# Spreads on 32-row strips in groups of three, with norm sums, shift and gate products moved off VectorE and the FFN bias moved off TensorE

## The edit

- `spread` uses the 32 rows that hold its value row, instead of 64, and the lists put up to three spreads beside each other. Neighbouring steps lie on different strips.
- The bias of the FFN was added by a matmul of its own (`two_rows` x `bias_rows`) in each output tile. Now GpSimd adds it to `x` before VectorE adds the product.
- Six of the sixteen layer norms get their sums from ScalarE (`row_sum`, `row_squares`) instead of VectorE's statistics. The first and the last norm are done in two halves.
- `shift` goes from VectorE to ScalarE (product) and GpSimd (sum). Six of eight gate products go from VectorE to ScalarE (`add_lnb`) and GpSimd (`times_gate`).
- The lists of all engines are in a new order.

```diff
@@ tensor
             def spread(m, i):
                 hf, dv = m // DV, 4 * STRIP[m % 4] + m // 4 % 4
-                rows = (LO, UP)[dv // 8]
+                rows = slice(32 * (dv // 4), 32 * (dv // 4) + 32)
...
-                nc.tensor.matmul(dst[:], two_rows[:], bias_rows[:], start=True, stop=False)
                 for c in range(CC):
...
-                    nc.tensor.matmul(dst[:], hi[:, c, t], wq[:, c, :], start=False, stop=False)
+                    nc.tensor.matmul(dst[:], hi[:, c, t], wq[:, c, :], start=(c == 0), stop=False)
...
-            project(1, 0, 0, (2, 3)); mix(2, 1, 0); spread(0, 0); mix(3, 0, 0); spread(1, 0); mix(3, 1, 0)
...
+            project(1, 0, 0, (2, 3)); mix(2, 1, 0); mix(3, 0, 0); spread(0, 0); spread(1, 0); spread(2, 0); mix(3, 1, 0)
...
@@ scalar
+            def row_sum(norm, tt, i):
...
+                activation(xh[:, tt, :], x[:, i * TT + tt, :], ACT.Identity, norm.sum_ready, accum_out=mv[:, tt, 0:1])
+
+            def row_squares(norm, tt, i):
...
+                activation(xh[:, tt, :], x[:, i * TT + tt, :], ACT.Square, norm.mv_ready, bias=sc[:, 1, tt:tt + 1], accum_out=mv[:, tt, 1:2])
...
+            def shift(c, i):
...
+                activation(xm[2][:, c, :], delta[:, c, :], ACT.Identity, xs_ready, scale=V["mu"][:, c:c + 1])
...
+            def add_lnb(hf, i):
+                act.wait_ge(on_ready.sem, on_ready.at(i, hf + 1))
+                activation(oc, oc, ACT.Identity, ob_ready, bias=V["lnb"][:, 0:1])
@@ vector
-            def shift(c, i):
...
-                stt(xm[2][:, c, :], delta[:, c, :], V["mu"][:, c:c + 1], xnT[:, c, 1:T + 1], ALU.mult, ALU.add, xx_ready)
...
             def add_f(norm, tt, i):
+                dve.wait_ge(norm.biased.sem, norm.biased.at(i, tt + 1))
                 add_out(norm, ("f_out", norm, tt, i), tt, i)
@@ gpsimd
+            def shift(c, i):
+                pool.wait_ge(xs_ready.sem, xs_ready.at(i, c + 1))
+                tensor_tensor(xm[2][:, c, :], xm[2][:, c, :], xnT[:, c, 1:T + 1], ALU.add, xx_ready)
+
+            def add_bias(norm, tt, i):
...
+                pool.wait_ge(norm.xh_ready.sem, norm.xh_ready.at(i, tt + 1))
+                tensor_tensor(x[:, i * TT + tt, :], x[:, i * TT + tt, :], bias_all[:], ALU.add, norm.biased)
+
+
+            def times_gate(hf, i):
+                g = sg[i % 2][:, hf, :]
+                pool.wait_ge(ob_ready.sem, ob_ready.at(i, hf + 1))
+                pool.wait_ge(sg_ready.sem, sg_ready.at(i, hf + 1))
+                tensor_tensor(g, oc, g, ALU.mult, og_ready)
```

More of the change, by code:

```diff
@@ L86, in hybrid_block @@
         minus4 = sb("minus4", [P, TT])
+        part = sb("part", [P, TT])
+        minus_part = sb("minus_part", [P, TT])
         var_scale = sb("var_scale", [P, TT])
@@ L189, in __init__ @@
                 self.x_added = signal(name + "_x_added", TT)
+                self.biased = signal(name + "_biased", TT)
+                self.sum_ready = signal(name + "_sum_ready", TT)
+                self.mean_ready = signal(name + "_mean_ready", 1)
+                self.half_step = signal(name + "_half_step", 4 if double else 3)
+                self.half_scale = signal(name + "_half_scale", 2)
         NA, NF1, NB, NF2 = Norm("a", False), Norm("f1", True), Norm("b", False), Norm("f2", True)
@@ L196, in hybrid_block, with sums_before, scale_done @@
                  (NF1, 3), (NB, 1), (NF2, 0), (NB, 2), (NF2, 1), (NB, 3), (NF2, 2), (NF2, 3)]
+        halved = [(NA, 0), (NF2, B - 1)]
+        by_sums = [(NA, 1), (NA, 2), (NA, 3), (NF1, 0), (NF1, 1), (NF1, 2)]
+        def sums_before(norm, i):
+            return sum(n is norm and row < i for n, row in by_sums)
+        def scale_done(norm, i):
+            return (norm.half_scale.sem, 2) if (norm, i) in halved else (norm.scale.sem, norm.scale.at(i - norm.first, 1))
         def norm_before(norm, i):
@@ L278, in hybrid_block @@
         scan_sum = psum[7]
[L279 to L286, removed]
+        N_VB = 3
+        vb = Order(psum[7 - N_VB:7])
+        front = Order(psum[0:7 - N_VB])
+        after_scan = [None] * N_VB + [(o_ready, B - 1, HF)]
+        for m in range(N_STEPS - N_VB, N_STEPS):
+            after_scan[((B - 1) * N_STEPS + m) % N_VB] = (state_ready, B - 1, m + 1)
+        late = Order(psum[7 - N_VB:7] + [scan_sum], after_scan)
         proj_no = {(MK, 0): 1, (MK, 1): 2, (MV, 0): 3, (MV, 1): 4, (MW, 0): 5, (MG, 0): 6, (MR, 0): 7, (MR, 1): 8}
@@ L619, in _ @@
[L619 to L622, removed]
@@ new lines, in _ @@
+            low_rank(1, 1, (0, 1)); spread(7, 0); spread(8, 0); spread(9, 0); head_sums(0, 0); low_rank(1, 1, (2, 3))
+            low_rank(0, 1, (0, 1)); spread(10, 0); spread(11, 0); bonus(1, 0); low_rank(0, 1, (2, 3)); mix(0, 0, 1)
+            head_sums(1, 0); spread(12, 0); spread(13, 0); spread(14, 0); mix(0, 1, 1); low_rank(2, 1, (0, 1))
+            low_rank(2, 1, (2, 3)); head_sums(2, 0); mix(1, 0, 1); spread(15, 0); spread(16, 0); spread(17, 0)
+            project(0, 0, 1, (0, 1)); project(0, 0, 1, (2, 3)); mix(1, 1, 1); head_sums(3, 0); spread(18, 0); spread(19, 0)
@@ new lines, in _ @@
+            mix(2, 0, 1); project(0, 1, 1, (0, 1)); mix(2, 1, 1); spread(20, 0); spread(21, 0); project(0, 1, 1, (2, 3))
+            project(1, 0, 1, (0, 1)); project(1, 0, 1, (2, 3)); mix(3, 0, 1); spread(22, 0); spread(23, 0); spread(24, 0)
+            mix(3, 1, 1); head_sums(4, 0); center(0, 0); project(1, 1, 1, (0, 1)); project(1, 1, 1, (2, 3)); mix(4, 0, 1)
+            variance(0, 0); spread(25, 0); spread(26, 0); spread(27, 0); mix(4, 1, 1); project_low(1, (0, 1))
+            project_low(1, (2, 3)); head_sums(5, 0); transpose_chunk(0, 2); transpose_chunk(1, 2); transpose_chunk(2, 2)
@@ new lines, in _ @@
+            head_sums(7, 2); spread(4, 3); spread(5, 3); project(4, 1, 3, (0, 1)); project(4, 1, 3, (2, 3))
+            unit_transposes(NF1, 0, 0, 0); spread(6, 3); center(1, 2); unit_transposes(NF1, 0, 1, 0); spread(7, 3); spread(8, 3)
+            spread(9, 3); bonus(0, 3); head_sums(0, 3); variance(1, 2); spread(10, 3); spread(11, 3); spread(12, 3)
+            unit_product(NF1, 0, 0); head_sums(1, 3); unit_product(NF1, 1, 0); unit_transposes(NF1, 1, 0, 0)
+            unit_transposes(NF1, 1, 1, 0); spread(13, 3); spread(14, 3); project_out(0, 2); project_out(1, 2); spread(15, 3)
@@ L738, in activation, with statistics_free @@
                 nc.scalar.activation(dst, src, func, **kw).then_inc(sig.sem, 1)
-            def split_bias():
-                act.wait_ge(consts_set, 5)
-                act.wait_ge(vecs_loaded, 16)
-                act.wait_ge(loaded, 16 * n_loads)
-                nc.scalar.activation(bias_rows[0:2, :], bias_raw, ACT.Copy).then_inc(split_hi, 1)
-                nc.scalar.activation(two_rows[:], two_raw, ACT.Copy).then_inc(split_hi, 1)
-            def normalise(norm, tt, i):
+            def statistics_free(norm, i):
+                before = norm_before(norm, i)
+                if before:
+                    act.wait_ge(*scale_done(*before))
+                    act.wait_ge(before[0].xT_psum.sem, before[0].xT_psum.at(before[1], CC))
+            def row_sum(norm, tt, i):
+                if tt == 0:
+                    statistics_free(norm, i)
+                    if norm is NA:
+                        act.wait_ge(x_loaded[i], 16)
+                    else:
+                        act.wait_ge(source[norm].x_added.sem, source[norm].x_added.at(i, TT))
+                activation(xh[:, tt, :], x[:, i * TT + tt, :], ACT.Identity, norm.sum_ready, accum_out=mv[:, tt, 0:1])
+            def row_squares(norm, tt, i):
+                if tt == 0:
+                    act.wait_ge(norm.mean_ready.sem, norm.mean_ready.at(i - norm.first, 1))
+                activation(xh[:, tt, :], x[:, i * TT + tt, :], ACT.Square, norm.mv_ready, bias=sc[:, 1, tt:tt + 1], accum_out=mv[:, tt, 1:2])
+            def normalise(norm, tt, i):
+                if (norm, i) in halved:
+                    if tt % 2 == 0:
+                        act.wait_ge(norm.half_scale.sem, tt // 2 + 1)
+                elif tt == 0:
+                    act.wait_ge(norm.scale.sem, norm.scale.at(i - norm.first, 1))
                 if tt == 0:
-                    act.wait_ge(norm.scale.sem, norm.scale.at(i, 1))
                     before = norm_before(norm, i)
@@ L758, in copy_xn @@
                 elif c == 0:
-                    act.wait_ge(consts_set, 5)
+                    act.wait_ge(consts_set, 4)
                 act.wait_ge(NA.xT_psum.sem, NA.xT_psum.at(i, c + 1))
                 activation(xnT[:, c, 1:T + 1], front.bank(("xT", c, i))[:], ACT.Copy, xn_ready)
+            def shift(c, i):
+                if i == 0 and c == 0:
+                    act.wait_ge(vecs_loaded, 16)
+                if i:
+                    act.wait_ge(proj_psum.sem, proj_psum.at(i - 1, proj_no[MG, 0]))
+                act.wait_ge(delta_ready.sem, delta_ready.at(i, c + 1))
```

(112 more changed lines are left out.)

617 lines of the change are left out of this document (291 added, 326 removed).

## The computation

```python
# recurrent attention (layer 1), on xn = layernorm(x)
delta = shifted(xn) - xn
lr = tanh((xn + delta * mu_x) @ Wx1)           # 5 low-rank parts
m_n = lr_n @ Wx2_n + x_bias_n                  # n = r, w, k, v, g
r, k, v = ((xn + delta * m_n) @ W_n for n in "rkv")
w = tanh((xn + delta * m_w) @ Ww_a) @ Ww_b + bw
g = tanh((xn + delta * m_g) @ Wg_a) @ Wg_b + bg
decay = exp(-exp(w))
for t in range(512):                           # per head
    o[t] = r[t] @ (S + bonus * outer(k[t], v[t]))
    S = decay[t] * S + outer(k[t], v[t])
o = headnorm(o) * ln_w + ln_b
x = x + (o * g * sigmoid(g)) @ Wo
# FFN (layers 2 and 4)
x = x + layernorm(layernorm(x), gamma, beta) @ ternary(weight).T + bias
# retention (layer 3)
x = x + (mish(xn @ wg.T) * groupnorm(((q @ k.T) * decay) @ v)) @ wo.T
```

## Where the time went without the edit

| | |
|---|---|
| median of 3 runs | 868.51 us (866.0 to 868.99) |
| profiled execution | 867.21 us, span 865.4 us |
| TensorE busy | 824.2 us (95%) |
| VectorE busy | 552.7 us (64%) |
| GpSimd busy | 487.3 us (56%) |
| ScalarE busy | 318.5 us (37%) |
| mean granted TensorE clock | 0.98 |

### One profiled run, no edit

How to read it: one execution, slowest core, us unless ns; L and a number is a source line. 1 busy time by engine, 2 the same in 40 slices (tenths; PEclk the granted TensorE clock), 3 DMA queues, 4 the chain that set the end, 5 groups by cost and what they waited for, 6 DMA issues and landing times. The chain is left out here.

```text
span 865.4 us, 9401 instructions
## 1 busy us (share of the span) xinstructions
PE 824.2 (95%) x3154; PEld 422.1 (49%) x3154; DVE 552.7 (64%) x851; ACT 318.5 (37%) x548; POOL 487.3 (56%) x617
## 2 busy tenths in 40 slices
PE   2899999999999999998998999999999999999996
PEld 1334333323333333342446776666665767476644
DVE  2678888878888898898964426534544455342651
ACT  3314403423033321572474255225342425224314
POOL 1485868758672796578844347333652454334722
PEclk9899999999999999996998999999999999999998
DMA  9210000000000000011104000000000200200002
GB/s 357 93 50 2 0 1 0 1 0 1 1 0 1 0 1 1 3 47 51 46 25 154 0 14 12 25 1 14 13 1 0 86 13 2 73 1 13 12 1 97
DMA packets 10929, 26.19 MB, mean 30 GB/s; under 512 B 1154, under 2 KB 2178, under 8 KB 10500
## 3 DMA queue, kind: packets, MB, share of 16 engines
q1 hardware_dynamic: 10884, 25.61, 8.4%
HBM read 21.41 MB, written 4.19 MB: 30 GB/s over the span
## 5 line engine op out<-in xcount | busy, mean ns | idle before, releaser
L1236 POOL TENSOR_TENSOR St<-St,rT 128x512 f32<-128x512 f32 x128 | 151.6, 1201 | 54.7 <-DVE St L1042 45.6
L1042 DVE TENSOR_TENSOR_SCAN St<-dT,bank 128x512 f32<-128x512 f32 x128 | 152.7, 1210 | 3.9 <-PE bank L480 1.8
L467 PE MATMUL bank<-vT,c_sel_row 64*128 64x512 f32 x256 | 118.5, 653 | 7.1 <-DVE St L1042 7.1
L1236 POOL TENSOR_TENSOR xm<-xm,xnT 128x512 f32<-128x512 f32 x80 | 94.0, 1194 | 44.3 <-DVE xm L963 44.3
L738 ACT ACTIVATE AT<-bank,c_shrink 128x512 f32<-128x512 f32 (+3 forms) x128 | 59.6, 531 | 143.8 <-PE bank L584 143.8
L960 DVE TENSOR_TENSOR bank<-bank,kT 128x512 f32<-128x512 f32 x128 | 86.5, 689 | 32.5 <-PE bank L467 31.8
L1236 POOL TENSOR_TENSOR AT<-AT,c_causal 128x128 f32<-128x128 f32 x128 | 66.1, 540 | 66.9 <-ACT AT L738 66.1
L960 DVE TENSOR_TENSOR x<-bank,x 128x512 f32<-128x512 f32 x64 | 43.6, 686 | 62.1 <-PE bank L528 43.5
L467 PEld LDWEIGHTS bank<-vT,c_sel_row 64*128 64x128 f32 x256 | 34.1, 190 | 76.4 <-issue 39.3
L963 DVE SCALAR_TENSOR_TENSOR xm<-bank,vecs,delta 128x512 f32<-128x512 f32 x80 | 57.9, 740 | 18.8 <-PE bank L417 18.8
L738 ACT ACTIVATE xh<-x,sc 128x512 f32<-128x512 f32 x64 | 50.3, 814 | 36.0 <-POOL sc L1236 35.0
(11 more groups left out here) (151 smaller groups left out, 1545.2 us busy)
## 6 DMA issues: line engine op xcount, KB each, us to landing
grow_of<-c_in_grow SPq DMA_DIRECT2D x14, 256.0 KB, 3.0
x<-x_in SPq DMA_DIRECT2D x3, 1024.0 KB, 11.0
out<-x SPq DMA_DIRECT2D x3, 1024.0 KB, 4.7
w_wx<-w_in_wx SPq DMA_DIRECT2D x1, 1280.0 KB, 7.9
x<-x_in SPq DMA_DIRECT2D x2, 512.0 KB, 3.9
x<-w_in_wq SPq DMA_DIRECT2D x1, 1024.0 KB, 12.6
mish<-w_in_q_b SPq DMA_DIRECT2D x2, 512.0 KB, 3.7
mish<-w_in_k_b SPq DMA_DIRECT2D x2, 512.0 KB, 3.5
```

Source lines behind the costliest of these rows:

```text
L467: nc.tensor.matmul(dst[:], CA["sel_row"][rows, dv % 8, :], vT[turn_of(i, hf)][rows, :], start=True, stop=True)\
L1042: nc.vector.tensor_tensor_scan(St[:, m % RING, 1:T + 1], dT[turn_of(i, m // DV)][:], vb.bank(("vb", m, i))[:], 0.0, ALU.mult, ALU.add)\
L1236: nc.gpsimd.tensor_tensor(dst, a, b, op).then_inc(sig.sem, 1)
```

## On the chip

The edit saved 5.4% of the run time.

The kernel takes 820.7 us (median of 4 runs, 819.73 to 822.63) against 867.87 us for the kernel before (median of 4 runs in the same set): a ratio of 0.9461, 95% interval 0.9435 to 0.9487, or 47.2 us less. The range held it; the forecast of 806 us was 14.7 us too low.

The account below looks back on a forecast made before the run. The prediction took TensorE to bound both parts of the kernel. From 868.5 us it subtracted 53 for the recurrence stretch, 8 for the bias in the second part and 1.5 for the halved norms: 806 us, range 792 to 832.

Parts of the forecast that it names:

- what bounds the kernel: From 30 to 450 us and after: TensorE bounds both parts, busy 408.32 of 420 us, then 403.78 of 416 us.
- the slots of the spreads: Spreads on TensorE: 53 runs of neighbours on 32-row strips need 60 slots or 64 us, allowing for some waits.
- what the spreads cost before: Spreads on TensorE: they cost 118.5 us, about one full matmul slot each; grouping them saves 55 us.
- 53 were forecast for the recurrence: Stretch from 30 to 450 us: 367 us instead of 420, 53 less.
- three engines that don't mesh: Recurrence: TensorE near 345 us, GpSimd 338, VectorE 315 don't mesh perfectly, so the stretch takes 367 us.
- the bias: Bias matmuls on TensorE: their 15.5 us go wholly, about half in each part.
- the part behind the recurrence: After 450 us: the second part gives 8 us through the bias.
- the start: Both ends of the kernel: the halved norms give perhaps 1.5 us.
- The way to slower: Recurrence: with three banks VectorE starves about 2.5 us at each of 53 groups; kernel 886 us; slower had chance 0.04.

## Looking back

### Why the prediction was right in direction and 15 us too high in its gain

**The main cause.** The kernel got faster mainly because spreads stand in groups and share TensorE's array. Three spreads on three strips of 32 rows take 1.15 us in 14 of 26 runs, about the time of one. With each spread on all 128 rows, so that none shares, and everything else as in the new kernel, it took 861.97 us: 42.2 us of the 47.2 us were gone. With the spreads on halves of 64 rows it took 831.56 us, so sharing on halves is worth 31.1 us of these, and the step from halves to strips 11.1 us. The old kernel shared some too, so 42.2 us is not exactly what the change added by sharing. Counted from the old kernel, the new order with halves of 64 rows, the bias product put back on TensorE, and work given to VectorE in place of what it lost in the recurrence, took 841.68 us: the order gives 25.3 us, and these three together the other 21.9 us (undone one by one they cost 11.1, 6.6 and 8.3 us). Most of the order's gain is busy time of TensorE; in the recurrence 6.6 of its 30.8 us are idle time of TensorE that is gone.

**Right: what bounds the kernel.** The prediction held that TensorE bounds both parts of the kernel, and that time taken from it counts until another engine fills up. Over the kernels before and after and the six variants the span is always 37 to 41 us more than TensorE's busy time. In the recurrence TensorE stays busy for 314.45 of 316.60 us while this stretch gets 44.4 us shorter. VectorE is at 92% now: statistics that kept it busy for 17.1 us more made the kernel 8.3 us longer, so it is close to being a bound as well, but its relief is the smaller part of the gain.

**Right: the slots of the spreads.** It counted 60 slots of 1.06 us (the time from one full matmul's start to the next), 64 us, for the spreads; their group measures 67.9 us, and no spread starts beside a mix. Some runs do wait, as it allowed for: 12 of the 26 threes take 1.26 to 2.45 us.

**Wrong in size: what the spreads cost before.** The prediction subtracted these 64 us from the 118.5 us of the old group and called the 55 us a saving of TensorE. But the old spreads on 64 rows ran beside mixes on the other half of the rows where they met: at 199.45 us a spread starts, at 199.47 us a mix. That time is in the busy time of both groups. TensorE as a whole, where it counts once, is busy for 42.6 us less, 824.2 to 781.6, with the bias in it; the groups of spreads, mixes and bias alone would say 74.6. The time followed the whole. (Spreads and mixes were recorded at the same time for 17.5 us before and for 1.6 us after.) In the old order with 32-row spreads as the only change, the groups of spreads and mixes fell by 11.3 us together, TensorE as a whole was busy for 12.5 us more, and the kernel took 881.41 us, 13.8 us more, a part of it from a lower granted clock (0.965 to 0.973 against 0.98). From first to last scan all parts of the change gave 44.4 us where 53 were forecast for the recurrence.

The Trainium skill, page "TensorEngine Tiling (Array Packing)", section "Tiling Modes", says that a change of the tiling mode, other than a change of tile within a mode, drains TensorE. The timelines agree as far as they go: a spread of 32 rows starts 1.06 us behind a pair of mixes on 64 rows (215.02 behind 213.96 us), where in the old kernel a spread and a mix, both on 64 rows, start together; the draining itself is in no row.

**Luck: two errors that cancel in part.** For a stretch of 420 us the prediction took TensorE's busy time from 408 to 345 us, 63 us less, and then allowed for three engines that don't mesh, so that TensorE would be idle for 22 us where it had been for 12. Measured from first to last scan, TensorE is busy for 36.8 us less (351.25 to 314.45), and its idle time fell from 9.75 to 2.15 us. So the saving was put about 26 us too high, and the loss in the mesh did not come. With its own saving and the 2 us of idle time that were measured, its sum would have come to about 786 us, below its range: that the range held owes something to luck.

**Wrong in size: the bias.** It put 15.5 us of bias matmuls down as gained in full, about half in each part. In the stretch from 30 to 450 us of the old kernel there are only 8 of the 32:

```profile
L523 PE MATMUL bank<-bias_rows,two_rows 128*128 128x512 f32 x8 | 3.9, 484 | 0.0
```

And put back on TensorE as a product of the same shape, with GpSimd's additions taken out, they cost 6.6 us (executions from 824.96 to 830.97 us against 820.7), and TensorE was busy for 9.6 us more. It is the same error as with the spreads: the group's busy time holds time in which a neighbour is recorded too. The products of an output tile start 0.23 us apart and are recorded for 0.39 to 0.40 us each.

**Wrong in size: the part behind the recurrence.** It gave 4.4 us instead of 8. TensorE's busy time there did fall by 7.8 us (421.76 to 413.93 from the last scan's start on), close to the 8 us that half of the bias group was to give, though 24 of the 32 bias matmuls lie behind 450 us and each is worth less; but TensorE is idle for 3.4 us more. A place where that may come from is in the trace of the new kernel. When the scans end, the last sample's chain has little beside it. The windows of that stretch (us; busy time and instructions of TensorE, its weight loads, VectorE, ScalarE, GpSimd; granted clock; share of the DMA engines; GB/s):

```profile
391.00:410.00 19.00, 16.02 (x44) 7.75 (x45) 7.17 (x12) 13.79 (x26) 13.55 (x13) 0.65 0.09 28
410.00:430.00 20.00, 16.08 (x60) 10.35 (x59) 10.90 (x25) 12.56 (x23) 13.21 (x13) 0.87 0.40 132
```

and the same place before, behind the last scan:

```profile
431.00:450.00 19.00, 17.08 (x73) 9.00 (x72) 12.37 (x24) 14.52 (x25) 9.02 (x10) 1.00 0.02 5
450.00:470.00 20.00, 16.57 (x62) 11.11 (x61) 9.17 (x23) 12.99 (x22) 9.54 (x13) 0.83 0.47 159
```

The granted clock averages 0.65 there, between the levels of 1.2 and 2.4 GHz, against 1.00 before; the waits ahead of it show in the new timeline, below a matmul of the same kind at full clock:

```profile
211.29 1.02 PE L509 MATMUL bank<-bv,c_head_center 128*128 128x512 f32 x2
...
386.26 1.29 PE L485 MATMUL bank<-vT,c_sel_row 32*128 32x512 f32 x2 [1.07 <-DVE St L1083]
391.65 2.08 PE L504 MATMUL bank<-rk,c_head_sum 128*128 128x512 f32 x2 [2.23 <-DVE x L1015]
396.57 2.05 PE L509 MATMUL bank<-bv,c_head_center 128*128 128x512 f32 x2 [0.98 <-DVE bv L1015]
```

The matmul that centers the heads takes 1.02 us at full clock (at 211.29 us) and 2.05 us here. That this stretch is where the time went is argued from the traces; no run tested it.

**Wrong in sign: the start.** It hoped for 1.5 us from the halved norms at both ends. The start got 4.1 us longer. The norm's first rows do come earlier (ScalarE normalises from 7.38 us instead of 9.19), but then:

```profile
25.12 0.63 ACT L753 ACTIVATE xh<-x 128x512 f32<-128x512 f32 x1 [7.87 <-DMA x<-x_in]
...
26.98 0.70 ACT L753 ACTIVATE xm<-delta,vecs 128x512 f32<-128x512 f32 x1
27.76 1.26 POOL L1275 TENSOR_TENSOR xm<-xm,xnT 128x512 f32<-128x512 f32 x1 [8.17 <-ACT xm L753]
29.07 5.19 PE L421 MATMUL bank<-xm,w_wx 128*128 128x512 f32 x8 [8.24 <-POOL xm L1275]
```

ScalarE's list has three row sums of the second sample ahead of the last shift of the first. The sums wait 7.87 us for the load of `x`, the shift stands behind them, and TensorE goes on at 29.07 us. Before, it went on at 24.29 us:

```profile
24.29 7.77 PE L403 MATMUL bank<-xm,w_wx 128*128 128x512 f32 x12 [6.17 <-DVE xm L963]
```

The trace shows this chain; no run undid it. The start also varies: the first scan starts at 71.7 to 74.4 us in the six kernels with the new lists and at 69.1 and 71.3 us in the two with the old, so the 4.1 us are a rough figure.

**The way to slower did not come.** The prediction's strongest rival was that VectorE starves at each group of three. VectorE's wait for spreads, ahead of the product with `k`, fell instead from 31.8 to 12.7 us (waits: total us, times, longest; before, then after):

```profile
DVE bank L960 <- PE bank L467: 31.8, 35, 2.2
DVE bank L1015 <- PE bank L485: 12.7, 24, 1.5
```

### What to carry to other kernels

A group's busy time is not its own when matmuls share the array or their records overlap: before you count it as a saving, look in the timeline for what runs beside it, take the distance from start to start, and compare the engine's total. In these kernels small matmuls shared only where the list put matmuls of the same tile shape next to each other, so a finer tile and the order had to come together; the finer tile alone made the kernel 13.8 us slower. And when work moves to another engine's in-order list, look at what then stands behind a wait for a load.

### What the runs showed of the hardware

- Spreads on 32 rows were never seen to run beside mixes on 64 rows: in the four traces with 32-row spreads none of the 256 spread instructions starts within 0.15 us of a mix's. With the same lists and 64-row spreads 26 do in the old order, 24 of them within 0.02 us, and 16 in the new one.
- Three 32-row matmuls with 512 columns in full precision, each into its own PSUM bank, take 1.13 to 1.15 us where none of them waits (14 of 26 runs); the same three on all rows take 2.74 to 2.84 us.
- On 64 rows three take 1.88 to 1.98 us where nothing stands beside them (17 of 18 runs; one took 2.50 us).
- Neighbouring products of an FFN output tile start 0.23 us apart and are recorded for 0.39 to 0.40 us each, so the group's busy time is more than what it costs: the bias matmuls were recorded for 15.5 us, and 32 products of their shape put back cost 6.6 us.
